# Copying the gather indices of the next edge group ahead of the gathers of the present one

## The edit

`indices` for group k+1 now stands in front of the gathers of group k, so that two index copies are in flight instead of one. The wait for the slot moves from `indices` to `gather`. `indices` has a new wait in its place: a slot of `src_ring` may be overwritten when the gathers that read it, those of group k-3, have landed. The copy for the first group of a layer stands ahead of the layer's barrier.

```diff
@@ indices(l, k)
-                if passes_edges(l):
-                    pool.wait_ge(s_edge_st[k.slot(4)], 16 * k.uses(4, EDGE_GROUPS, l))
-                else:
-                    pool.wait_ge(s_edge_te, nth(worked(l, k), 4))
+                if not (l == 0 and isinstance(k.n, int) and k.n < 4):
+                    pool.wait_ge(s_gathered[k.slot(4)], 16 * NG * (k.uses(4, EDGE_GROUPS, l) - 1))
                 pool.tensor_copy(src_ring[:, k.slot(4), :], src_tab[:, bass.ds(NG * k.n, NG)]).then_inc(s_src, 1)
@@ gather(l, k, tiles)
+                if passes_edges(l):
+                    pool.wait_ge(s_edge_st[k.slot(4)], 16 * k.uses(4, EDGE_GROUPS, l))
+                else:
+                    pool.wait_ge(s_edge_te, nth(worked(l, k), 4))
                 pool.wait_ge(s_src, l * EDGE_GROUPS + k.n + 1)
                 pool.sem_inc(s_idle, 1)
                 for j in tiles:
@@ fast()
                 def gather_group(l, k):
-                    indices(l, k)
+                    indices(l, k.plus(1))
                     gather(l, k, range(NG))
                     columns(l, k)
                 for l in range(LAYERS + 1):
+                    indices(l, At(0 if l else 1, 0, BODY))
                     if l:
```

More of the change, by code:

```diff
@@ L622, in indices, with gather @@
                     return
+                if not (l == 0 and isinstance(k.n, int) and k.n < 4):
+                    pool.wait_ge(s_gathered[k.slot(4)], 16 * NG * (k.uses(4, EDGE_GROUPS, l) - 1))
+                pool.tensor_copy(src_ring[:, k.slot(4), :], src_tab[:, bass.ds(NG * k.n, NG)]).then_inc(s_src, 1)
+            def gather(l, k, tiles):
+                if k.outside(EDGE_GROUPS):
+                    return
                 if passes_edges(l):
@@ L626, in indices @@
                     pool.wait_ge(s_edge_te, nth(worked(l, k), 4))
[L627 to L632, removed]
                 pool.wait_ge(s_src, l * EDGE_GROUPS + k.n + 1)
```

## The program it belongs to

```python
def conv(h, i):                                  # three times: layers 0, 1, 2
    msg = h[src] * edge_weight[:, None]
    agg = segment_sum(msg, dst, N)
    return agg @ W_rel[i] + b_rel[i] + h @ W_root[i]
h = relu(conv(x, 0)); h = relu(conv(h, 1)); h = conv(h, 2)
x1 = layernorm(x + h)
src_feat = x1[src]                               # layer 3
msg = src_feat @ W[g] + b[g]                     # g = edge_type // 10, one of three
out = segment_sum(msg, dst, N) / max(degree, 1)
result = layernorm(x1 + relu(out))
```

## The kernel as it stood

| what | value |
|---|---|
| median of 3 runs | 1560.88 us (1558.37 to 1564.47) |
| profiled execution | 1571.73 us, of which the span is 1569.9 us |
| busy share of the span | PE 79%, DVE 65%, POOL 54%, ACT 47% |
| granted TensorE clock, mean | 0.925 of full speed |

### Profiler output for the unedited kernel

How to read it: one execution, slowest core, us unless ns; L and a number is a source line. 1 busy time by engine, 2 the same in 40 slices (tenths; PEclk the granted TensorE clock), 3 DMA queues, 4 the chain that set the end, 5 groups by cost and what they waited for, 6 DMA issues and landing times.

```text
span 1569.9 us, 36603 instructions
## 1 busy us (share of the span) xinstructions
PE 1240.4 (79%) x6476; PEld 880.9 (56%) x6476; DVE 1017.6 (65%) x4104; ACT 731.9 (47%) x1674; POOL 851.4 (54%) x1252
## 2 busy tenths in 40 slices
PE   0599999999389988788377776677659999988994
PEld 0488888787267766566254544455424545544453
DVE  5556555555145553445178997788706999978887
ACT  0144443222034441111057776676713777766666
POOL 4766665650467776650467765553065666655520
PEclk9899999999699999999689998999858999989995
DMA  2599999999467889999489998999725676678885
GB/s 62 151 291 306 302 298 328 358 359 329 151 201 245 256 250 322 347 349 315 143 249 299 312 299 289 326 344 353 248 64 140 203 215 206 203 233 262 261 257 196
DMA packets 293062, 405.07 MB, mean 258 GB/s; under 512 B 43478, under 2 KB 202839, under 8 KB 292970
## 3 DMA queue, kind: packets, MB, share of 16 engines
q10 hardware_dynamic: 87120, 267.46, 46.4%
q1 hardware_dynamic: 180538, 84.87, 21.2%
q0 software_dynamic: 25312, 51.78, 12.7%
HBM read 223.98 MB, written 179.96 MB: 257 GB/s over the span
## 4 chain that ended last, share of the span: by engine, by line
DMA 24%; PE 21%; issue 17%; DVE 15%; POOL 8%; SPq 8%; ACT 3%; DVEq 2%; ACTq 1%; POOLq 0%
DMA win<-edge_rows 10%; POOL gather_ring L636 8%; PE ps_node L1230 5%; SPq L535 5%; PE ps_node L1223 5%; DVE ln_stats L1011 4%; PE ps_pair L1253 4%; DMA resid<-in_x 3%; DMA edge_rows<-gather_ring 2%; DMA feat_t<-spill 2%; PE ps_pair L1200 2%; SPq L528 2%; DVE place L951 2%; DMA edge_rows<-edge_out 2%; DVE ln_mv L1022 2%
## 5 line engine op out<-in xcount | busy, mean ns | idle before, releaser
L636 POOL DMA_INDIRECT gather_ring<-h,src_ring x588 | 562.6, 957 | 263.8 <-issue 143.7
L1230 PEld LDWEIGHTS ps_node<-place,win 128*128 128x128 f32 x1764 | 293.7, 198 | 232.9 <-DVE place L951 118.2
L1230 PE MATMUL ps_node<-place,win 128*128 128x171 f32 (+1 forms) x1764 | 323.2, 320 | 71.4 <-DVE place L951 71.3
L1383 ACT ACTIVATE next_t<-ps_node,rel_bt 128x512 f32<-128x512 f32 x294 | 200.4, 682 | 266.3 <-PE ps_node L1230 217.2
L951 DVE TENSOR_SCALAR place<-iota_row,rel_dst,win 128x171 f32<-128x171 f32 (+1 forms) x882 | 280.9, 373 | 0.3
L1223 PE MATMUL ps_node<-feat_t,root_w 128*128 128x512 f32 x380 | 205.5, 623 | 49.7 <-DMA feat_t<-spill 45.5
L1437 ACT ACTIVATE rows<-pre,ln_shift,ln_rstd 128x128 f32<-128x128 f32 x576 | 235.6, 481 | 15.4 <-issue 7.6
L928 DVE TENSOR_TENSOR rel_dst<-win,third_base 128x3 f32<-128x3 f32 x294 | 47.6, 162 | 289.1 <-DMA win<-edge_rows 284.3
L636 POOL DMA_INDIRECT gather_ring<-in_x,src_ring x196 | 187.1, 954 | 86.2 <-issue 46.5
L1253 PE MATMUL ps_pair<-rel_w,next_t 128*128 128x128 f32 x1568 | 212.7, 280 | 14.9 <-ACT next_t L1383 14.8
L1253 PEld LDWEIGHTS ps_pair<-rel_w,next_t 128*128 128x128 f32 x1568 | 200.0, 195 | 20.0 <-ACT next_t L1383 11.7
(11 more groups left out here) (115 smaller groups left out, 1211.4 us busy)
## 6 DMA issues: line engine op xcount, KB each, us to landing
h<-rows ACTq DMA_DIRECT2D x121, 512.0 KB
win<-edge_rows SPq DMA_DIRECT2D x882, 66.0 KB
edge_rows<-edge_out ACTq DMA_DIRECT2D x98, 264.0 KB
edge_rows<-gather_ring ACTq DMA_DIRECT2D x98, 264.0 KB
feat_t<-in_x_t ACTq DMA_DIRECT2D x49, 512.0 KB
resid<-in_x ACTq DMA_DIRECT2D x49, 512.0 KB
out_x<-rows ACTq DMA_DIRECT2D x49, 512.0 KB
spill<-next_t ACTq DMA_DIRECT2D x46, 512.0 KB
```

Of the source, the lines that this page charges most:

```text
L636: pool.indirect_dma_start(out=gather_ring[:, k.slot(4), j, 0:D], out_offset=None, in_=h_tabs[l][:, :], in_offset=bass.IndirectOffsetOnAxis ...
L1230: op = pe.matmul(bank[:, lo:hi], rows_j[:, 0:D], place_j, start=False, stop=(j == kind.count - 1))
L1383: act.activation(next_t[:, g.slot(4), :], ps_node[b][:, :], func, bias=rel_bt[:, l:l + 1]).then_inc(s_next, 1)
```

## Forecast, written ahead of the run

GpSimd's gather issue was taken to set the pace for 176 us of layer 1 and at the starts of layers 2 and 3. Savings of 2.0 + 9.0 + 3.6 + 1.0 = 15.6 us from 1560.9 gave 1545.3 us, range 1536 to 1555.

## Timing with the edit

The kernel now needs 1.1% less time.

The changed kernel takes 1545.18 us (median of 20 runs, 1540.35 to 1565.28), the kernel before 1562.04 us (20 runs, 1553.93 to 1580.97). The ratio is 0.9893, with a 95% interval of 0.9872 to 0.9913, so the change saves 16.7 us (13.6 to 20.0). The forecast was 1545.3 us.

The account below looks back on a forecast made before the run.

Parts of the forecast that it names:

- The wait for the copy: GpSimd, each group: idle before the first gather falls from 0.81 to 0.30 us, saving 0.51; bounds nothing to 0.81.
- The pace of layer 1: Layer 1, 22 of 30 groups: step falls from 5.86 to 5.45 us, between GpSimd's 5.35 and SyncE's 5.53; 9.0 us.
- late next: After the change, SyncE's window loads would be the next work to come late; its own work about 5.53 us a step.
- The start of layer 1: Layer 1's first four groups, gathered ahead of step 0: 4 x 0.51 = 2.0 us saved.
- The next four steps: Layer 1, the four steps after its start: no gain, since TensorE's granted clock is still below full.
- Layers 2 and 3: Layer 2's groups 0 to 6 save 3.6 us, layer 3's first two groups 1.0 us; later parts nothing.
- The sum: Whole kernel: 2.0 + 9.0 + 3.6 + 1.0 = 15.6 us saved; layer 0 gives nothing.
- Nothing removed: Rival: a gather may need its 0.76 us after any copy, so no gain, 1560.9 us; chance 0.11.
- SyncE takes the pace: Rival, layer 1: SyncE binds at 5.53 us a step, jitter leaving half the gain, 0.16; 1550.8 us; chance 0.14.
- More than the forecast: Rival: the full 0.81 us goes and TensorE paces layer 1 at 5.26; 26.9 us saved, 1534.0; chance 0.04.
- Slower by the new wait: Rival: where features are spilled, landings over 10.7 us stop GpSimd at the copy; 14 us would give 1618; chance 0.03.
- waits for landed gathers: Sign of a wrong prediction: GpSimd showing such waits in front of its copies; they were expected always to be over.

Follow-up runs that it names:

- wait_next_copy: Changed kernel, but group k's gathers also wait for the copy directly in front of them; ratio 1.0015 to the kernel before.
- no_copies: Changed kernel without index copies, gathers reading the table directly and GpSimd's group loop written out; ratio 0.9867 to the kernel before.
- two_loads: Changed kernel with two SyncE window loads per node group in layers 0 to 2 instead of three; 1535.04 us, ratio 0.9815 to the kernel before.
- before_again: The kernel before, unchanged, profiled a second time; that execution took 1569.74 us.
- after_again: The changed kernel, unchanged, measured and profiled again; ratio 0.9903 to the kernel before.
- two_waits: The kernel before with a second index copy per group, which waits for the first and for which the gathers wait; ratio 1.0102.
- two_holds: The kernel before with each index copy cut in halves, two gathers waiting behind each half; ratio 1.0206.
- layer1_only: The kernel before with the new order in layer 1 alone; ratio 0.9912.
- not_layer1: The kernel before with the new order in all layers but layer 1; ratio 0.9952.

## Looking back

### Why the prediction came out right

**The wait for the copy.** Right in its cause, and shown: wait_next_copy puts the wait back without anything else, and the gain is gone. Its size was taken too small. I took 0.30 us as what remains, from the gathers next to it, and 0.16 remains: 0.65 us saved per group, between the forecast 0.51 and the upper bound of 0.81. The rule of the Trainium skill (Perfetto Trace Analysis, GPSIMD Engine Instruction) to go by spacings gave 0.56 here, nearer, but short as well: the group came out at 5.21 us by spacing, below the 5.30 of four gathers and two copies, since a gather behind a copy may start sooner than one behind a gather.

**The pace of layer 1.** The forecast step was 5.45 us, between GpSimd and SyncE, and 8 to 29 gives 114.1 to 115.8 us in three executions with the change there, a mean of 115.2 or 5.49 a step; the four without it give 123.4, or 5.88. The gain is 8.2 us in these 21 steps, where I had 9.0 in 22. That window loads are "late next" was right: no_copies and two_loads tell SyncE from GpSimd.

**The start of layer 1.** Forecast 2.0 us, measured 30.0 - 27.3 = 2.7: four times 0.65 is 2.6. The very first gather keeps its long start, 0.74 us, because it stands behind the barrier.

**The next four steps.** This is the term that failed. I gave them nothing because TensorE's clock was not yet full there, and they gained 26.75 - 23.43 = 3.3 us (means of the four and the three executions). The clock was no reason: before, the chain is on GpSimd here too, and ScalarE waited 5.31, 3.72 and 3.57 us for gathers between 437 and 456 us. Four steps at 0.4 would be 1.6. The rest is about what a pause on GpSimd costs that I had not seen. That these two make up the whole is not shown, since the granted clock of the stretch differs as well (0.87, 0.94, 0.87 and 0.87 without the change, 0.93, 1.00 and 0.93 with it); between before_again at 0.94 and after_again at 0.93 the gain is 2.9 us. The pause on GpSimd's timeline, before and after, at the 217th gather from the program's start counted from 0:

```profile
434.08 0.97 POOL L636 DMA_INDIRECT gather_ring<-h,src_ring  x1 [0.81 <-POOL src_ring L627]
437.09 0.94 POOL L636 DMA_INDIRECT gather_ring<-h,src_ring  x1 [2.04 <-issue]
```

```profile
430.72 0.97 POOL L639 DMA_INDIRECT gather_ring<-h,src_ring  x1 [0.16 <-POOL src_ring L626]
431.99 0.94 POOL L639 DMA_INDIRECT gather_ring<-h,src_ring  x1 [0.30 <-issue]
```

2.04 us of idle time, 1.74 more than the others have, is there before, and gone after. That it goes with the held sequencer is what the other traces show, with one exception. In the kernel before it comes every 104 gathers, at numbers 113, 217, 321, 425, 529, 633 and 737. In wait_next_copy, two_waits and two_holds all seven are there. In layer1_only 217 and 321 are gone, which lie in layer 1, and 425 in layer 2 stays; in not_layer1 217 and 321 stay and 425 is gone; in the changed kernel all three are gone. The other four lie in layer 0, late in layer 2 and in layer 3, where GpSimd waits for slots, and stay. So a sequencer that runs ahead hides this pause too. The exception: in no_copies 217 and 425 are gone, but at 321 the next gather still starts 2.56 us after the one before it, where 1.27 is usual. What the pause is, the traces don't say.

**Layers 2 and 3.** Layer 2 gained 58.7 - 53.7 = 5.0 us up to the write of group 8 (means of four and three executions), where I had 3.6: seven groups at 0.65 are 4.6, and the pause at number 425, which lies in group 8, would add 1.74, so that not all of the two came through. In layer 3, where I had 1.0, the first write comes 0.7 us earlier (22.3 for 23.0) if wait_next_copy, at 20.8, is left aside, and 0.1 if it is counted; this term is not shown.

**The sum.** 2.7 + 3.3 + 8.2 + 5.0 + 0.7 = 19.9 us, at the upper end of the interval of 13.6 to 20.0, and 4.3 above my 15.6. The whole gain was 16.7, and the kernel before, from whose 1560.9 the forecast was reckoned, came out at 1562.0 in 20 runs. That the median agrees with the forecast within 0.2 us is therefore partly luck. Layer 1's time after the write of group 29 was 1.6 us longer on average with the change (174.9 for 173.3), but single executions of it go from 170.2 to 176.8, so whether anything is given back there can't be told. The same holds for layer 0, which I gave nothing and left out of this sum: layer 1's first gather comes at 404.7, 407.6 and 409.3 us with the change in layer 0 (after, after_again, not_layer1) and at 401.9, 404.0, 404.7 and 404.9 without its effect (wait_next_copy, layer1_only, before, before_again), 3.3 us later on average. TensorE's granted clock from 70 to 80 us was 0.83, 0.66 and 0.66 in the first three, and 1.00, 1.00, 0.83 and 0.83 in the other four. The two together would take the 19.9 to 15.0, but that the change causes either is not shown.

**The rivals.** *Nothing removed*: excluded by the 0.16. *SyncE takes the pace*: it does, but at 5.49, not at 5.53 with jitter on top. *More than the forecast*: for the gap it was nearer than I thought (0.65 of 0.81), but TensorE's 5.26 was not reached, since SyncE stood in between; with SyncE's loads cut it is (two_loads). *Slower by the new wait*: not seen. GpSimd's waits in the whole run, after:

```profile
POOL src_ring L626 <- DMA h<-rows: 144.9, 3, 50.9
...
POOL src_ring L626 <- DMA gather_ring<-h,src_ring: 11.8, 2, 6.4
POOL src_ring L626 <- DMA gather_ring<-in_x,src_ring: 3.7, 1, 3.7
```

I had named waits for landed gathers as a sign that the prediction is wrong. The copies waited for them three times, each time at the copy that stands ahead of a barrier. In front of layer 2 it reads so:

```profile
697.92 0.18 POOL L626 COPY src_ring<-src_tab 128x4 int32<-128x4 int32 x1 [5.38 <-DMA gather_ring<-h,src_ring]
741.84 0.19 POOL L626 COPY src_ring<-src_tab 128x4 int32 x1 [43.74 <-DMA h<-rows]
```

Those 5.38 us lie inside the wait for the barrier, which follows and ends at 741.84.

**The start of layer 3.** It explains a part of why the profiled executions differ by more than the medians: 56.2 - 50.0 = 6.2 of the 14 us. The windows after layer 3's first gather, before (its first gather at 1143 us), then after (at 1120 us):

```profile
1163.00:1173.00 10.00, 10.00 (x19) 3.29 (x18) 1.72 (x4) 1.85 (x5) 7.15 (x13) 0.50 0.26 79
1173.00:1183.00 10.00, 10.00 (x21) 4.04 (x22) 2.23 (x6) 1.85 (x5) 7.17 (x10) 0.50 0.37 96
1183.00:1193.00 10.00, 7.92 (x25) 3.12 (x23) 4.27 (x10) 2.48 (x7) 5.59 (x8) 0.83 0.49 136
```

```profile
1130.00:1140.00 10.00, 8.36 (x16) 3.06 (x16) 0.86 (x2) 1.22 (x3) 7.85 (x15) 0.50 0.17 46
1140.00:1150.00 10.00, 10.00 (x26) 4.09 (x26) 2.58 (x6) 2.47 (x7) 8.15 (x14) 0.66 0.27 80
1150.00:1160.00 10.00, 7.93 (x26) 2.93 (x25) 4.18 (x10) 3.69 (x10) 6.66 (x13) 1.00 0.48 141
```

TensorE has little to do around the barrier (1.09 us busy in the first ten of layer 3, in both), and its granted clock stays at 0.50, the lower of its levels (1.2 GHz), for about 43 us of layer 3 in the one execution and 27 in the other. In not_layer1, which has the new order in layer 3, it also took about 40 us until the clock rose, and in wait_next_copy, which has the wait there, about 15. So it varies with either order, and the time to the write of group 4 (the table's last column) goes from 48.1 to 60.5 us where the gathers wait for their copy and from 46.5 to 55.4 where they don't. Whether the change shifts it on average stays open.

### What to carry to other kernels

A gather on GpSimd that waits for something copied right in front of it pays its whole start-up after the copy (0.81 us here); copied one group earlier, as here, the gather starts 0.65 us sooner. Look for such a price at every wait where the chain shows "issue" behind a sequencer's release, and give it a value only once a trace shows it, since its neighbours mislead by half. Then ask at once who is late next: here it was SyncE's issue of window loads, 7% below the old step (5.49 and 5.88 us), and taking work off that queue was worth another 12 us. About 6 of them lie in the stretch that SyncE had come to bound (115.0 to 109.0 us, means of two executions each); the rest lies elsewhere, where the same edit also helps the kernel before.

### What the hardware showed beside this

- A gather behind a copy starts 0.16 us after it, sooner than a gather behind a gather (0.30).
- A copy behind a hold starts after 0.17 us, a gather behind a hold after 0.81.
- GpSimd's gathers paused for 2.04 us every 104 gathers, and where the sequencer was not held the pause vanished, but for one place in one trace (number 321 in no_copies).
- TensorE's granted clock stayed at its lower level for about 16 to 55 us after layer 3's first gather in the executions of the table, differently in executions of one and the same kernel (about 43 and 55 us in the two of the kernel before).
